# Local attention: GpSimd takes the second product quarter, the softmax division in halves, keys and values amid the output, five tiles' statistics together

## The chip, the cores and the metric

One core of one Trainium2 chip. The metric is device microseconds (us) of one execution of the whole program. The program computes two transformer-like layers; the change touches only its first stage, a windowed (local) attention with its layer norm.

The engines are named as in the profile: PE is the matrix engine (TensorE), PEld its weight loads, DVE the vector engine (VectorE), ACT the scalar engine (ScalarE), POOL is GpSimd, SP is the engine that issues most loads. Each engine runs its own instructions in order. They meet only at semaphores.

## What is computed

The stage under change is the first line of the reference, `x = x + tanh(g) * local_attention(layernorm(x), ctx)`, with this in the middle (8 heads of 8 channels, a window of 16 positions along an axis of 512, a batch of 16 rows of 64 channels):

```python
q, k, v = Wq @ x + bq, Wk @ cond + bk, Wv @ cond + bv     # pointwise over channels
k_win, v_win = windows of 16 of the padded k and v        # at every one of the 512 positions
dots = einsum('bhdt,bhdtw->bhtw', qh, k_win) * scale
attn = softmax(dots, axis=-1)                             # over the 16 positions of the window
out  = einsum('bhtw,bhdtw->bhdt', attn, v_win)
return Wo @ out + bo
```

Behind it come a routed low-rank layer, a rotary attention over 32 heads and a gated layer with 4-bit weights. They follow one after the other, each in a block of its own.

## The kernel before

The 1024 rows of x are cut in eight tiles of 128 rows by 512 columns (`NT = 8`); a tile holds two batch rows of 64 channels on the 128 partitions. `windowed_attention` writes out, engine by engine, a loop of steps `s = 0 .. 9`. Step `s` works on two or three tiles at once: the products and scores of tile `s`, the softmax and weighted values of tile `i = s - 1`, and the output of tile `s - 2`. The order of instructions on each engine is by hand; nothing plans it.

What happens to a tile, with the names used below:

- **Statistics** (`statistics`, L512 to L514, DVE): mean and variance of a row, then POOL raises the variance to the power -0.5 (`scale_of_rows`, L358), then DVE makes the normalised rows `xn` (`normalise`, L520), an operation that reads x in SBUF with the mean and the scale as per-row scalars.
- **Projections** (PE): keys and values (`keys_values`, L627) and queries (`queries`, L634). ACT adds the bias and writes `kpad`, `vpad` (L421, L426), and the queries twice, `q` in SBUF (L434) and in PSUM in place (`QB`, L435).
- **Products** (`products`, L324): q times the keys shifted by each of 16 window positions, in four quarters of four positions. DVE does quarters 0, 1, 2 from `QB` in PSUM, POOL does quarter 3 from `q` in SBUF.
- **Scores**: PE adds the products up over the 8 channels of a head (`reduce_heads(half, e)`, L649, four calls of four matmuls a tile); half 0 takes quarters 0 and 1, half 1 takes 2 and 3. ACT copies each half out (`scores_out`, L460), PE turns them so that positions are on partitions (`scores_turned`, L676).
- **Softmax**: DVE takes the maximum (L559) and subtracts it (L560), ACT does the exponential (L472), DVE the sum (L568), the reciprocal (L569) and the product with it, `att` (L572), in one instruction of 1024 columns.
- **Back**: ACT rounds `att` to its high part in two halves (`high_half`, L446), POOL subtracts for the low part (`low_half`, L369), PE turns both back (`turn_back`, L686), ACT copies out (`turned_half`, L453).
- **Values**: for each of 16 window positions PE spreads the weights over the channels (`spread_window`, L702) into a ring of three PSUM banks, and DVE multiplies by the shifted values, `r` (L610, 16 a tile). POOL adds r pairwise (L398, four a tile).
- **Output**: PE (`output`, L660 and L664) adds x and eight matmuls into a bank, ACT adds the bias and writes x (`output_out`, L440), DVE takes the new row statistics (`next_sums`, L758).

Within the 16 positions PE also does other work at fixed places: `turn_back` of the second half behind position 2, head sums behind positions 3, 7 and 9 (`HEADS_AT`), the next queries behind 11, the turn of the scores behind 12. While PE does such a block, DVE lives on what the ring of three holds. In the steps at the end (`s == NT` and later) the rows of the next layer's norm are made in between (`next_row` L765, `norm_low` L790).

## Time and profile before

| | |
|---|---|
| median of 3 runs | 1097.15 us (1096.7 to 1097.34) |
| the profiled execution's own time | 1095.16 us |
| its span in the profile | 1093.0 us |
| busy over the whole span | PE 93%, DVE 63%, POOL 50%, ACT 39% |
| the changed stage | from 0 to about 242 us |
| its DVE | 192.5 us busy of the first 25 to 245 us |
| lengths between the maxima (L559) of tiles 0 to 7 | 26.57, 25.38, 26.50, 26.52, 25.40, 26.50, 26.07 us |

A profile is one execution; its times are microseconds from the start of the span. The last row gives the pace of the loop: the maximum of the scores of a tile is the first DVE instruction of a step, and the distance from one to the next is the length of a step. The page's busy shares are means over the whole program and say little about this stage, in which other engines are busy than later on.

### The profile page before, as it was taken

Reading aid. Unit: us, or ns where it says so; the run is one execution under the profiler, and the core shown is the slowest. Engines: PE = TensorE matmul, PEld = TensorE weight load, DVE = VectorE, ACT = ScalarE, POOL = GpSimd, SP = SyncE. Lnnn points to the kernel's source line nnn. Section 1 sums busy time; section 2 is a strip of 40 time slices with the busy share of each in tenths; the row PEclk is TensorE's granted clock in tenths of the full one; section 3 lists DMA queues with packets and bytes.
Section 4 is the critical chain, followed back from the end, with each engine's and each line's share of the span. In section 5 each row is a group of like instructions: output and inputs, shape, how many; then the busy total and the mean of one; then the engine's idle time right before and its main releaser. Section 6 shows DMA issues by size and latency. Waiting matters only on the chain. (4 is left out here: it accounts for less than half of the span.)

```text
span 1093.0 us, 13751 instructions
## 1 busy us (share of the span) xinstructions
PE 1015.4 (93%) x4712; PEld 732.9 (67%) x4712; DVE 693.7 (63%) x1107; ACT 425.8 (39%) x1226; POOL 549.6 (50%) x396
## 2 busy tenths in 40 slices
PE   5688888879779999999999999999999979999998
PEld 1344443446467777777777777777777757888787
DVE  4899998878855776666667677765555552222223
ACT  3233333223214555455555454454534541212121
POOL 3566666545727667657766678653441120313021
PEclk9899999889888999999999999999999998999999
DMA  8000000002122434334433444420101005120002
GB/s 276 1 1 1 0 1 1 1 22 71 38 54 96 131 114 136 91 98 137 139 97 105 147 164 143 131 91 30 44 25 38 1 1 162 40 57 15 1 1 77
DMA packets 60964, 75.93 MB, mean 69 GB/s; under 512 B 8444, under 2 KB 44068, under 8 KB 60888
## 3 DMA queue, kind: packets, MB, share of 16 engines
q1 hardware_dynamic: 56032, 57.66, 16.7%
q0 software_dynamic: 4144, 17.04, 5.1%
q8 instruction: 38, 0.62, 0.2%
q10 hardware_dynamic: 720, 0.36, 0.1%
q14 instruction: 30, 0.25, 0.1%
HBM read 64.37 MB, written 10.68 MB: 69 GB/s over the span
## 5 line engine op out<-in xcount | busy, mean ns | idle before, releaser
L798 PE MATMUL ps<-xh,wqh 128*128 128x512 f32 (+1 forms) x432 | 176.2, 408 | 6.6 <-PEq L1289 5.1
L800 PE MATMUL ps<-xh,wql 128*128 128x512 f32 (+1 forms) x432 | 170.2, 394 | 0.0
L799 PE MATMUL ps<-xl,wqh 128*128 128x512 f32 (+1 forms) x432 | 169.2, 392 | 0.0
L1431 POOL TENSOR_TENSOR shared<-shared 128x512 f32<-128x512 f32 x64 | 87.7, 1370 | 143.2 <-DVE shared L1592 142.5
L1507 ACT ACTIVATE c_xn<-c_xn,c_mn 128x64 f32<-128x64 f32 x256 | 85.9, 337 | 90.8 <-DVE c_mn L1606 90.8
L798 PE MATMUL ps<-woh,oh 128*128 128x512 f32 x256 | 103.4, 404 | 4.3 <-DVE ol L1618 4.3
L1590 DVE TENSOR_TENSOR shared<-ps,cs 128x512 f32<-128x512 f32 x80 | 55.3, 691 | 79.7 <-PE ps L800 75.1
L398 POOL TENSOR_TENSOR r<-r 128x1024 f32<-128x1024 f32 x32 | 76.2, 2380 | 53.7 <-DVE r L610 53.6
L798 PEld LDWEIGHTS ps<-xh,wqh 128*128 128x128 f32 (+1 forms) x432 | 81.2, 188 | 31.7 <-issue 14.8
L799 PE MATMUL ps<-wol,oh 128*128 128x512 f32 x256 | 101.5, 396 | 0.0
L800 PE MATMUL ps<-woh,ol 128*128 128x512 f32 x256 | 101.3, 396 | 0.0
L800 PEld LDWEIGHTS ps<-xh,wql 128*128 128x128 f32 (+1 forms) x432 | 81.2, 188 | 18.8
L610 DVE TENSOR_TENSOR r<-ps,vpad 128x512 f32<-128x512 f32 x128 | 80.6, 684 | 18.2 <-PE ps L702 17.6
L799 PEld LDWEIGHTS ps<-xl,wqh 128*128 128x128 f32 (+1 forms) x432 | 81.5, 189 | 15.9
L1517 ACT ACTIVATE c_xn<-c_xn,c_rs 128x64 f32<-128x64 f32 x256 | 68.1, 338 | 40.4 <-DVE c_rs L1614 39.4
L1632 DVE SCALAR_TENSOR_TENSOR x<-ps,gate,x 128x512 f32<-128x512 f32 x64 | 48.0, 750 | 55.1 <-PE ps L800 54.3
L1850 POOL TENSOR_TENSOR wql<-stage,wqh 128x512 fp32r<-128x512 f32 (+1 forms) x22 | 28.5, 1314 | 104.0 <-ACT wqh L1844 104.0
L1740 PEld LDWEIGHTS ps<-shared 128*128 128x128 f32 x512 | 66.3, 193 | 10.3 <-issue 6.8
L1531 ACT ACTIVATE oh<-ps 128x512 fp32r<-128x512 f32 x64 | 37.9, 593 | 86.3 <-PE ps L1765 86.3
L1740 PE MATMUL ps<-shared 128*128 128x64 f32 x512 | 65.4, 271 | 5.0 <-POOL shared L1431 3.8
L915 DVE TENSOR_SCALAR qraw<-qraw,nib 128x344 int32<-128x344 int32 (+2 forms) x43 | 60.6, 1410 | 13.5 <-DMA qraw<-in_gate_qweight 5.4
L1618 DVE TENSOR_TENSOR ol<-ps,oh 128x512 fp32r<-128x512 f32 x64 | 44.1, 690 | 38.6 <-ACT oh L1531 36.1
(182 smaller groups left out, 2174.0 us busy)
## 6 DMA issues: line engine op xcount, KB each, us to landing
stage<-in_wq SPq DMA_DIRECT2D x16, 512.0 KB
stage<-in_wo SPq DMA_DIRECT2D x16, 512.0 KB
w_wide<-dq SPq DMA_DIRECT2D x32, 172.0 KB, 2.7
stage<-w_wide SPq DMA_DIRECT2D x20, 256.0 KB, 3.0
qraw<-in_gate_qweight SPq DMA_DIRECT2D x16, 172.0 KB
qraw<-in_up_qweight SPq DMA_DIRECT2D x16, 172.0 KB
qraw<-in_down_qweight SPq DMA_DIRECT2D x10, 256.0 KB
w_down<-dq SPq DMA_DIRECT2D x10, 256.0 KB, 2.5
```

Of the source, the lines that this page charges most:

```text
L398: pool.tensor_tensor(r2[:, 2 * m:2 * m + 2, :], r[:, w:w + 2, :], r[:, w + GW:w + GW + 2, :], ALU.add).then_inc(rsum_ready, 1)
L610: dve.tensor_tensor(r[:, w, :], RING[(2 + n) % 3], vpad[:, i % 3, w:w + D], ALU.mult)\
L798: pe.matmul(dst, lh, rh, start=(first and c == 0), stop=False)
L799: pe.matmul(dst, lh, rl, start=False, stop=False)
L800: last = pe.matmul(dst, ll, rh, start=False, stop=(final and c == chunks - 1))
L915: dve.tensor_scalar(raw, raw, g["nib"][0:rows, 0:1], 15, ALU.logical_shift_right, ALU.bitwise_and).then_inc(g["qn_ready"], 1)
L1431: pool.tensor_tensor(qT[:, h * TPH:(h + 1) * TPH, :, p - 1, :], turn(ra), turn(rb), ALU.add)\
L1507: act.activation(part, part, ACT.Exp, scale=-1.0, bias=mn[:, c % 2, u:u + 1], accum_out=sm[:, c % 2, u:u + 1]).then_inc(exp_ready, 1)
L1517: last = act.activation(pr[:, c % 2, u * C:(u + 1) * C], s[:, c % 2, u * C:(u + 1) * C], ACT.Copy, scale=rs[:, c % 2, u:u + 1])
L1590: dve.tensor_tensor(A, bank, cs[:, 0, :].unsqueeze(1).broadcast_to([P, nb, C]), ALU.mult)
L1632: dve.scalar_tensor_tensor(x[:, i, :], ps[:, WO[c % 2], :], gate[:, 1:2], x[:, i, :], ALU.mult, ALU.add)\
L1740: last = pe.matmul(dst[:, u * C:(u + 1) * C], qT[:, i, k, 2 * hp:2 * hp + 2, :].rearrange("p h t -> p (h t)"), kT[:, i * P + k * C:i * P + ...
```

## The change

In words, all of it in `windowed_attention` and the arrays that it loads:

- **Products**: POOL does quarter 1 (`POOL_PART`), DVE quarters 0, 2, 3 (`DVE_PARTS`). Head sums of half 0 now wait for DVE's first quarter and for POOL; those of half 1 for all of DVE's.
- **PE's order**: both head sums of half 0 stand around `turn_back(i, 0)`, ahead of the window positions. Behind positions 5 and 8 come those of half 1, behind 11 the turn of the scores, behind 14 the next queries. `scores_out(s, 0)` on ACT moves between the two `turned_half`.
- **Division**: `att` is made in two instructions of 512 columns, and each `high_half` waits for its own.
- **Keys and values** of the tile after next are computed inside `output`, behind its first two pairs, and no longer behind it. On ACT they, and the high halves, come ahead of `output_out`.
- **Statistics**: tile 2 ahead of the loop; tiles 3 to 7 together in step 0, with one POOL instruction for all five scales. `normalise(s + 2)` moves from behind the last DVE quarter to the place right behind the subtraction of the maximum (L560); that of tile 2 stands at the end of step 0.
- **First loads**: weights, bias and gates are one array, loaded by ACT's queue; `sel` and `spread` are one array, loaded on SP's queue with `ident` behind the first two tiles. ACT issues one load in place of five, SP one more than before. In step 0 the first value projection stands behind the first queries, and the queries of tile 1 behind the turn of the scores.

```diff
-        PART_LAST = PARTS - 1
-        HEADS_AT = {3: (0, 1), 7: (1, 0), 9: (1, 1)}
+        DVE_PARTS = (0, 2, 3)
+        POOL_PART = 1
+        HEADS_AT = {5: (1, 0), 8: (1, 1)}
...
-            sp.dma_start(w4[:, :, :], a["W4"].rearrange("p (j c) -> p j c", j=4)).then_inc(w4_landed, 16)
...
+                if i == 1:
+                    sp.dma_start(sel_spread[:, :], a["sel_spread"]).then_inc(tables_landed, 16)
+                    sp.dma_start(ident[:, :], a["ident"]).then_inc(tables_landed, 16)
...
-            scale_of_rows(0)
-            scale_of_rows(1)
+            scale_of_rows(0, 1, 1)
+            scale_of_rows(1, 2, 2)
+            scale_of_rows(2, 3, 3)
...
-                        pool.wait_ge(prod_used, 2 * s)
-                    products(pool, q[:, :], s, PART_LAST).then_inc(last_prod_ready, 1)
+                        pool.wait_ge(prod_used, 2 * s - 1)
+                    products(pool, q[:, :], s, POOL_PART).then_inc(pool_prod_ready, 1)
...
-                if s + 2 < NT:
-                    scale_of_rows(s + 2)
+                if s == 0:
+                    scale_of_rows(3, NT, 4)
...
-            act.dma_start(bias[:, :], a["bias"]).then_inc(small_landed, 16)
-            act.dma_start(graw[:, :], a["gates"].partition_broadcast(P)).then_inc(small_landed, 16)
-            act.dma_start(sel[:, :, :], a["sel"].rearrange("p (a b) -> p a b", a=2)).then_inc(tables_landed, 16)
-            act.dma_start(ident[:, :], a["ident"]).then_inc(tables_landed, 16)
-            act.dma_start(spread_f[:, :, :], a["spread"].rearrange("p (w c) -> p w c", w=GW)).then_inc(tables_landed, 16)
-            act.wait_ge(small_landed, 32)
+            act.dma_start(packed[:, :], a["W4"]).then_inc(w4_landed, 16)
+            act.wait_ge(w4_landed, 16)
...
+                if s + 1 < NT:
+                    keys(s + 1)
+                    values(s + 1)
+                if 1 <= s <= NT:
+                    high_half(i, 0)
+                    high_half(i, 1)
                 if s >= 2:
                     output_out(s - 2)
-                if s + 1 < NT:
-                    keys_values(s + 1)
                 if 1 <= s <= NT:
-                    act.wait_ge(att_ready, s)
-                    high_half(i, 0)
-                    high_half(i, 1)
...
                     turned_half(i, 0)
+                if s < NT:
+                    scores_out(s, 0)
+                if 1 <= s <= NT:
                     turned_half(i, 1)
...
+                if 1 <= s and s + 2 < NT:
+                    normalise(s + 2)
                 if s < NT:
                     part_of_products(s, 0)
...
-                    dve.tensor_tensor(att[:, :, :, :], T_win,
-                                      rs[:, :, :].unsqueeze(2).broadcast_to([P, D // P, WIN, BH]), ALU.mult)\
-                       .then_inc(att_ready, 1)
+                    for h in range(2):
+                        if s >= 2:
+                            dve.wait_ge(lo_ready, 2 * (i - 1) + h + 1)
+                        windows = slice(h * HALFW, (h + 1) * HALFW)
+                        dve.tensor_tensor(att[:, :, windows, :], T_win[:, :, windows, :],
+                                          rs[:, :, :].unsqueeze(2).broadcast_to([P, D // P, HALFW, BH]), ALU.mult)\
+                           .then_inc(att_ready, 1)
                 if s < NT:
-                    part_of_products(s, 1)
-                if s + 2 < NT:
-                    statistics(s + 2)
+                    part_of_products(s, 2)
+                if s == 0:
+                    part_of_products(s, 3)
+                    statistics(3, NT)
+                    normalise(2)
...
-                if s < NT:
-                    part_of_products(s, 2)
-                if s + 2 < NT:
-                    normalise(s + 2)
+                if 1 <= s < NT:
+                    part_of_products(s, 3)
...
                 for pair in range(WIN // 4):
+                    if pair == 2 and i + 3 < NT:
+                        keys_values(i + 3)
                     pe.wait_ge(rsum_ready, 4 * i + pair + 1)
...
-                if s + 1 < NT:
+                elif s + 1 < NT:
                     keys_values(s + 1)
...
                 if 1 <= s <= NT:
+                    if s < NT:
+                        reduce_heads(s, 0, 0)
                     turn_back(i, 0)
                     if s < NT:
-                        reduce_heads(s, 0, 0)
+                        reduce_heads(s, 0, 1)
...
-                        if n == 11 and s + 1 < NT:
+                        if n == 11 and s < NT:
+                            scores_turned(s)
+                        if n == 14 and s + 1 < NT:
                             queries(s + 1)
-                        if n == 12 and s < NT:
-                            scores_turned(s)
...
+                    scores_turned(0)
                     queries(1)
-                    scores_turned(0)
```

## Rows read from the trace of the kernel before

**Rows 1.** Stretches: length, busy PE, PEld, DVE, ACT, POOL; granted clock; DMA.

```profile
52.29:156.09 103.80, 91.34 (x385) 43.37 (x384) 95.79 (x118) 34.35 (x48) 66.57 (x32) 0.97 0.00 1
130.69:156.09 25.40, 22.20 (x97) 10.52 (x96) 23.89 (x31) 8.59 (x12) 16.65 (x8) 1.00 0.00 1
156.09:208.66 52.57, 45.68 (x187) 21.57 (x186) 45.05 (x51) 14.68 (x20) 32.13 (x14) 0.90 0.00 1
```

**Rows 2.** DVE in order of time, step 5: start, duration, instruction, idle before.

```profile
130.69 1.22 DVE L559 TENSOR_REDUCE mx<-ps 128x64 f32<-128x1024 f32 x1
...
133.09 2.28 DVE L324 TENSOR_TENSOR prod<-ps,kpad 128x2048 f32<-128x2048 f32 x1
...
137.12 1.22 DVE L572 TENSOR_TENSOR att<-ps,rs 128x1024 f32<-128x1024 f32 x1
...
140.46 0.68 DVE L512 BATCH_NORM_STATS2 stats<-x 128x6 f32<-128x512 f32 x1
...
141.46 0.68 DVE L758 BATCH_NORM_STATS2 stats<-x 128x6 f32<-128x512 f32 x1
...
144.25 0.54 DVE L520 TENSOR_SCALAR xn<-x,mv,rstd 128x512 f32<-128x512 f32 x1
144.71 2.48 DVE L610 TENSOR_TENSOR r<-ps,vpad 128x512 f32<-128x512 f32 x4
147.48 2.48 DVE L610 TENSOR_TENSOR r<-ps,vpad 128x512 f32<-128x512 f32 x4 [0.30 <-PE ps L702]
...
154.28 1.89 DVE L610 TENSOR_TENSOR r<-ps,vpad 128x512 f32<-128x512 f32 x3 [0.34 <-PE ps L702]
```

**Rows 3.** PE in order of time, from the end of step 5 into step 6.

```profile
155.41 7.03 PE L664 MATMUL ps<-r,wo_gated 128*128 128x512 f32 x16
162.28 1.88 PE L627 MATMUL ps<-ctxt,w 128*128 128x512 f32 x4
166.80 1.30 PE L686 MATMUL ps<-ident,stack 128*128 128x128 f32 x8 [2.64 <-POOL stack L369]
```

**Rows 4.** POOL in order of time, at the start of step 6.

```profile
156.25 2.35 POOL L398 TENSOR_TENSOR r<-r 128x1024 f32<-128x1024 f32 x1 [0.64 <-DVE r L610]
158.56 4.18 POOL L324 TENSOR_TENSOR prod<-q,kpad 128x2048 f32<-128x2048 f32 x1
```

**Rows 5.** DVE, then POOL, in the last steps of the stage.

```profile
217.14 0.97 DVE L765 TENSOR_SCALAR xn<-x,mv,rstd 128x512 f32<-128x512 f32 x1
...
230.31 0.54 DVE L765 TENSOR_SCALAR xn<-x,mv,rstd 128x512 f32<-128x512 f32 x1
...
216.56 1.27 POOL L369 TENSOR_TENSOR stack<-att,stack 128x512 fp32r<-128x512 f32 x1 [3.38 <-ACT stack L446]
...
217.78 1.47 POOL L369 TENSOR_TENSOR stack<-att,stack 128x512 fp32r<-128x512 f32 x1
...
230.47 2.58 POOL L398 TENSOR_TENSOR r<-r 128x1024 f32<-128x1024 f32 x1
```

**Rows 6.** DVE and POOL at one moment of the rotary stage.

```profile
495.71 2.63 DVE L915 TENSOR_SCALAR qraw<-qraw,nib 128x344 int32<-128x344 int32 x1 [0.62 <-DMA qraw<-in_up_qweight]
...
494.51 1.29 POOL L1431 TENSOR_TENSOR shared<-shared 128x512 f32<-128x512 f32 x1
495.75 2.38 POOL L226 TENSOR_TENSOR wql<-stage,wqh 128x1024 fp32r<-128x1024 f32 x1
```

**Rows 7.** The start: PE, then DVE and POOL, in order of time.

```profile
7.10 3.66 PE L627 MATMUL ps<-ctxt,w 128*128 128x512 f32 x4 [7.10 <-DMA ctxt<-in_ctx]
...
17.47 3.54 PE L649 MATMUL ps<-prod,sel 128*32 128x512 f32 x16 [3.89 <-DVE prod L324]
...
12.93 4.49 DVE L324 TENSOR_TENSOR prod<-ps,kpad 128x2048 f32<-128x2048 f32 x2 [2.71 <-ACT ps L435]
...
25.72 1.23 DVE L559 TENSOR_REDUCE mx<-ps 128x64 f32<-128x1024 f32 x1 [4.65 <-PE ps L676]
...
25.61 4.17 POOL L324 TENSOR_TENSOR prod<-q,kpad 128x2048 f32<-128x2048 f32 x1 [6.56 <-ACT q L434]
```

More of the change, by code:

```diff
@@ L354, in _, with scale_of_rows @@
             pool.wait_ge(half_set, 1)
-            def scale_of_rows(i):
-                pool.wait_ge(var_ready, i + 1)
-                pool.tensor_tensor(rstd[:, i:i + 1], veps[:, i:i + 1], mhalf[:, i:i + 1], ALU.pow).then_inc(rstd_ready, 1)
+            def scale_of_rows(first, last, groups):
+                pool.wait_ge(var_ready, groups)
+                pool.tensor_tensor(rstd[:, first:last], veps[:, first:last], mhalf[:, first:last], ALU.pow).then_inc(rstd_ready, 1)
             def next_scales(first, last, groups):
@@ L413, in _, with keys, values @@
             act.wait_ge(pad_zeroed, 2)
-            def keys_values(i):
+            def keys(i):
                 act.wait_ge(kv_done, 2 * i + 1)
                 if i >= 2:
-                    act.wait_ge(prod_ready, PART_LAST * (i - 1))
-                    act.wait_ge(last_prod_ready, i - 1)
+                    act.wait_ge(prod_ready, len(DVE_PARTS) * (i - 1))
+                    act.wait_ge(pool_prod_ready, i - 1)
                 act.activation(kpad[:, i % 2, PAD_L:PAD_L + D], RING[0], ACT.Identity, bias=bias[:, 1:2])\
                    .then_inc(kv_ready, 1)
+            def values(i):
                 act.wait_ge(kv_done, 2 * i + 2)
@@ L442, in high_half @@
             def high_half(i, h):
+                act.wait_ge(att_ready, 2 * i + h + 1)
                 if i >= 1:
@@ L460, in scores_out @@
                 act.activation(sc[:, grp, :], S, ACT.Copy).then_inc(sc_ready, 1)
-            keys_values(0)
+            keys(0)
             queries(0)
-            act.wait_ge(tables_landed, 48)
+            values(0)
+            act.wait_ge(tables_landed, 32)
             act.activation(spread[:, :, :], spread_f[:, :, :], ACT.Copy).then_inc(spread_ready, 1)
-            act.wait_ge(w4_landed, 16)
             act.activation(wo_gated[:, :], w4[:, 3, :], ACT.Copy, scale=gate[:, 0:1]).then_inc(gate_ready, 1)
@@ L493, in _ @@
                 if s < NT:
-                    scores_out(s, 0)
                     scores_out(s, 1)
@@ L508, in link, with statistics @@
                 dve.wait_ge(dve_step, chain[0])
-            def statistics(i):
-                dve.wait_ge(x_landed[i], 16)
-                link(dve.bn_stats(stats[:, i, :], x[:, i, :]))
-                link(dve.bn_aggr(mv[:, i, :], stats[:, i, :]))
-                dve.tensor_scalar(veps[:, i:i + 1], mv[:, i, 1:2], EPS, None, ALU.add).then_inc(var_ready, 1)
+            def statistics(first, last):
+                for i in range(first, last):
+                    dve.wait_ge(x_landed[i], 16)
+                    done = dve.bn_stats(stats[:, i, :], x[:, i, :])
+                link(done)
+                for i in range(first, last):
+                    done = dve.bn_aggr(mv[:, i, :], stats[:, i, :])
+                link(done)
+                dve.tensor_scalar(veps[:, first:last], mv[:, first:last, 1], EPS, None, ALU.add).then_inc(var_ready, 1)
             def normalise(i):
-                dve.wait_ge(rstd_ready, i + 1)
+                dve.wait_ge(rstd_ready, min(i, 3) + 1)
                 if i >= 2:
@@ L548, in next_row @@
                 norm_rows(dve, g, n1, xn, i)
-            statistics(0)
+            statistics(0, 1)
             normalise(0)
-            statistics(1)
+            statistics(1, 2)
             normalise(1)
+            statistics(2, 3)
             for s in range(NT + 2):
@@ L617, in _, with keys_values @@
             pe.wait_ge(w4_landed, 16)
-            def keys_values(i):
+            def keys_values(i, only=(1, 2)):
                 pe.wait_ge(ctx_landed[i], 16)
@@ L625, in keys_values @@
                     pe.wait_ge(r_ready, WIN * (i - 2))
-                for j in (1, 2):
+                for j in only:
                     pe.matmul(RING[j - 1], w4[:, j, :], ctxt[:, i, :], start=True, stop=True).then_inc(kv_done, 1)
@@ L681, in turn_back @@
                 pe.wait_ge(lo_ready, 2 * i + h + 1)
+                if h == 0:
+                    pe.wait_ge(att_ready, 2 * i + 2)
                 if h == 1:
@@ L703, in spread_window @@
                   .then_inc(spread_done, 1)
-            keys_values(0)
+            keys_values(0, only=(1,))
             queries(0)
-            pe.wait_ge(tables_landed, 48)
+            keys_values(0, only=(2,))
+            pe.wait_ge(tables_landed, 32)
             for s in range(NT + 2):
@@ L2111 @@
     }
-    arrays["W4"] = _np.concatenate([block_diagonal(i["L0_xattn_W" + n]) for n in "qkvo"], axis=1)
-    arrays["bias"] = _np.stack([_np.concatenate([i["L0_xattn_b" + n]] * BT) for n in "qkvo"], axis=1)
-    arrays["gates"] = _np.concatenate([i["g_xattn"], i["g_ffn"]])
+    bias = _np.stack([_np.concatenate([i["L0_xattn_b" + n]] * BT) for n in "qkvo"], axis=1)
+    gates = _np.broadcast_to(_np.concatenate([i["g_xattn"], i["g_ffn"]]), (P, 4))
+    arrays["W4"] = _np.concatenate([block_diagonal(i["L0_xattn_W" + n]) for n in "qkvo"] + [bias, gates], axis=1)
     for n in "qkvo":
```

33 lines of the change are left out of this document (16 added, 17 removed).

## The prediction, written before the changed kernel was run

> **What bounds the kernel now.** I read the page first, for the share of the changed stage: it ends near 242 us of a span of 1093.0, nothing behind it is edited, and the next block begins when the last one ends. So what the stage saves, the program saves. Then I cut the loop into stretches from one maximum to the next. [rows 1] show DVE busy 23.89 of the 25.40 us of step 5, PE 22.20, POOL 16.65: DVE sets the pace and PE is close behind. Steps 2 to 5 take 103.80 us, which is 2.20 more than four times 25.40. The other half of the picture is the granted clock: 1.00 in step 5, 0.97 over the four steps, 0.90 over steps 6 and 7. So the reader has two quantities to follow: what DVE does in a step, and where PE stands idle and loses its clock.
>
> DVE's order in step 5 [rows 2] gives the first. From the maximum (130.69) to the first r (144.71) pass 14.02 us without a wait; in them is a statistics block of 1.00 us (140.46 to 141.46) and a normalise of 0.46 (144.25 to 144.71). From there to the next maximum (156.09) pass 11.38 us with four gaps of 0.30, 0.30, 0.30 and 0.34: there PE was away on head sums, queries and the turn of the scores.
>
> PE's order gives the second. It ends keys and values at 164.16 and waits 2.64 us to 166.80 for POOL's low half [rows 3]. Behind that wait the clock falls in some steps, which costs those about 1.1 us (half of the 2.20 above, in two steps).
>
> **The change, part by part.**
>
> *Statistics together.* Steps 1 to 5 lose the block of 1.00 us each on DVE. It is not free: five tiles are now done in step 0, about 3.9 us (five at 0.60, the rest 0.9). It lies there in the 4.65 us in which DVE waited for the scores of tile 0 [rows 7].
>
> *Division in halves.* One instruction of 1.22 us becomes two of 512 columns. The r instructions, of that size and also from PSUM, pace at 0.60 (four in 2.48) [rows 2]: 1.20 against about 1.15, so +0.05 a step, bounds 0 and +0.2. In exchange the chain high half, low half, turn back starts 0.6 us sooner.
>
> *PE's order.* The blocks inside the 16 positions now stand three positions apart: the second half of `turn_back` behind 2, head sums behind 5 and 8, the turn of the scores behind 11, queries behind 14; the head sums that stood behind 3, next to `turn_back`, are gone from there. A block that comes alone costs 0.30 [rows 2]. One that finds the ring full behind a fresh gap should cost less, since DVE is then behind PE. I take 0.30, 0.1, 0.1 and 0.05, so 0.55 in place of 1.24 a step; bounds 0 and 1.24.
>
> *Keys and values amid the output, head sums ahead of the turn.* PE's output starts where it did or up to 0.8 us later (the queries now stand in front of the last position), so with the keys and values inside it ends at about maximum + 8.9 (it was 164.16 - 156.09 = 8.07). The head sums of half 0 follow (about 1.0: sixteen such matmuls took 3.54 at the low clock [rows 7], eight at the full one a quarter of that and a bit), to + 9.9. The first half of `att` starts at 137.12 - 130.69 = 6.43, plus 0.46 for the normalise that now stands in front: 6.9, and ends at 7.6. The high half on ACT (by r's pace, an estimate of 0.6) and the low half (1.27, the POOL row of that kind in [rows 5]) make 9.5. So PE's wait of 2.64 is gone. From 9.9 the turn, ACT's copy and a first position lead to about + 12.7. DVE gets there at 14.02 - 1.00 + 0.05 = 13.07. DVE stays the limit by 0.4 us, and the clock should stay up.
>
> *The products.* POOL keeps one quarter, of 4.18 us [rows 4], only another. It is now needed at the first head sums: it starts at 158.56 - 156.09 = 2.5 and ends at + 6.7, before + 8.9. Hidden; the margin is 2.2 us.
>
> *Steps 2 to 5:* 13.07 + 11.38 - 1.24 + 0.55 = 23.76 each, 95.0 for 103.80: **-8.8**. *Steps 6 and 7* had no statistics, and step 6 and 7 no normalise: 13.07 - 0.46 = 12.6 and 10.7 make 23.3 each, 46.6 for 52.57 [rows 1]: **-6.0**, part of it the low clock (0.90 there).
>
> *Normalise moved.* This is the edit that speaks against the change. In [rows 2] it runs at 144.25, when POOL is idle. It moves to where the first quarter of products was, maximum + 2.40 (133.09 - 130.69). There POOL is in its last pair sum, 0.16 to 2.51 behind the maximum, and goes on at once, at 2.47, to the 4.18 us quarter [rows 4]. And this kind of DVE instruction, SBUF to SBUF with per-row scalars, doesn't run beside POOL: at 217.14 it took 0.97 in place of 0.54 and ended 0.28 behind the POOL instruction (217.83), and the POOL instruction after it took 1.47 for 1.27 [rows 5]. It got in between two that followed each other without a pause. At 230.31, 0.16 before POOL's next, it took 0.54, and POOL's 2.58 for 2.35. So in steps 2 to 5 I expect it to slip in at + 2.51 and to cost what it did: +0, with 0.2 on POOL, hidden. But another of this kind, on int32, was issued 0.04 before POOL's next instruction and was held through all of that, 2.63 us [rows 6]. The Trainium skill names the resource: in "GPSIMD Engine Reference", section Specifications, GpSimd's SBUF interfaces are shared with VectorE, and DVE instructions in a two-port mode contend. It does not say who wins at the seam of two GpSimd instructions; by its rule alone the move is only a risk.
>
> In step 1 there is no seam. POOL's quarter started 0.11 before the maximum (25.61 and 25.72) with the queries computed ahead of the turn of the scores; with the two swapped it starts one turn and one pair of query matmuls later, about + 1.8. At + 2.4 it is running and holds the normalise until 1.8 + 4.2 + 0.3 = 6.3, in place of 2.9: +3.4, less 0.2 of waiting for `QB` there. Bounds 0 (the queries come so late that the normalise is first) and 3.7. The rest of step 1 gains 0.8, since most of its wait is a chain with a slow PE that DVE's 1.00 us doesn't shorten. Step 1: **+2.4**.
>
> *Start.* First matmul at 7.10, set by the load of ctx; the loads in front of it are now two large ones in place of six with three tiny-rowed ones. No row shows that load by itself, so the gain has bounds 0 and 3; I take 1.6, a first matmul at 5.5. From the first matmul to DVE's first quarter are 5.8 us (12.93) [rows 7]; two value matmuls at low clock (3.66 for four) leave this chain, so `QB` is there near 9.6. But POOL now makes the scale of tile 2 before its quarter, for which x of tile 2 must have landed and been summed: an estimate of 10.5 (9.6 if that costs nothing, 12.4 as now if it is late), its quarter done at 14.7. The head sums started at 17.47 and the maximum at 25.72, 8.25 later, in which the queries (two matmuls, near 0.9) stood before the turn. That gives a maximum at 21.5 (clock up) to 23.0; DVE's own work there, three quarters, statistics, normalise, ends at 21.3. I take 22.1: **-3.6**, bounds -1 and -4.2. ACT's four issues fewer and SP's one more lie before the first landing.
>
> *End.* Step 8 has no quarter and no queries. High halves now come before `output_out`, so x of tile 6 comes 0.6 later to DVE, and the halves 1 us sooner to PE; DVE waited 0.61 there. **0**, bounds ±0.6.
>
> Sum: -3.6 + 2.4 - 8.8 - 6.0 = -16.0 on a span of 1093.0, so 1077.0; the execution's own time is 2.16 above its span and the median of the runs 2.0 above that: 1097.15 - 16.0 = **1081.1**.
>
> **The rivals.**
>
> *It slips in everywhere,* also in step 1 (the queries late by 0.6 us, for instance by a low clock): 1081.1 - 3.2 = 1077.9. Chance 0.13.
>
> *PE's clock stays low in each step:* PE has 0.4 us left where it had more, and if it falls as in two of four steps now, the 1.1 us come back in six steps: 1081.1 + 6.6 = 1087.7. For it: PE is busy 22.2 of a step that shrinks to 23.8. Against: in [rows 3] the clock fell behind a wait of 2.64, and that wait is gone. Chance 0.12.
>
> *The normalise is held through the quarter in steps 2 to 5* (the other side). As at 495.71: from + 2.4 to 6.65 + 0.28 = 6.93, for 2.93, +4.0 a step on the engine that sets the pace, four times 16.0: 1097.1, no change. PE then waits 3 to 4 us before the turn back and may lose its clock each time, 1.1 each, up to 1101.5: slower. It decides from the point where more than all of 16.0 is lost, so where the hold meets any low clock. For it: [rows 6]; the lead here is 0.07 us, nearer to its 0.04 than to 0.16. Against: the only instructions of the same operation and shape got in. Chance 0.23.
>
> *The loop doesn't get shorter,* because the gaps only move (0.30 for each of four) and the start gains nothing: -8.8 becomes -6.0, the start 0: 1087.5, inside the range; it is counted with the second.
>
> Forecast: 0.52. What a measurement of this kernel can tell from no change is about 0.2%, 2.2 us. Faster: 0.52 + 0.13 + 0.12, and 0.02 of the held case, 0.79; same 0.10 and slower 0.11, both from it. The range goes from 1075 (start at its best, no gaps) to 1096, where only the held case is left out. The forecast's own is 1077 to 1085.
>
> **What would show it.** Normalise in steps 2 to 5 of 0.5 us behind a maximum + 2.4 and one of about 4 in step 1; held would be 4 us in each. Maxima of tiles 1 to 5 about 23.8 us apart; the first at 22. PE without a wait for POOL's low half, granted clock near 1.00 from step 2 on. Four gaps in r of 0.55 together. Wrong it is if the hold is everywhere, if the turned order leaves DVE waiting for the first position, or if the loads don't land sooner.

## The result, and the profile after

| | before | changed |
|---|---|---|
| median of 13 runs | 1095.63 us (1092.45 to 1098.02) | 1091.51 us (1088.81 to 1093.51) |
| ratio | | 0.9967, 95% interval 0.9955 to 0.9979 |
| the profiled execution's own time | 1095.16 us | 1092.63 us |
| its span | 1093.0 us | 1090.8 us |

The change gained 0.33%, some 4 us; 16.0 were forecast. The stretches of the changed kernel answer to [rows 1]: step 1, steps 2 to 5, steps 6 and 7.

```profile
22.85:49.81 26.96, 18.51 (x82) 8.47 (x81) 25.36 (x27) 8.75 (x13) 13.79 (x6) 0.81 0.01 1
49.81:161.37 111.56, 95.97 (x386) 45.35 (x385) 107.77 (x109) 35.03 (x49) 65.38 (x29) 0.92 0.00 1
161.37:206.57 45.20, 43.06 (x188) 20.02 (x187) 44.53 (x54) 14.90 (x21) 32.44 (x14) 1.00 0.00 1
```

The stage falls into two parts with opposite signs. Steps 6 and 7 take 45.20 us for 52.57, both engines are nearly full and the clock is at its upper level. Steps 2 to 5 take 111.56 for 103.80, although the statistics have left them: DVE is busy 107.77 us in them, where 95.79 were enough before. An engine that has less to do and is busy longer may be held inside an instruction; the lines below show that it is. The account of the span: start -2.87, step 1 +0.39, steps 2 to 5 +7.76, steps 6 and 7 -7.37, the rest about -0.1; together -2.2.

One step shows which instruction it is. DVE, then POOL, then PE, in order of time, step 3 of the changed kernel (answers to [rows 2 to 4]):

```profile
78.56 1.22 DVE L573 TENSOR_REDUCE mx<-ps 128x64 f32<-128x1024 f32 x1
79.81 1.23 DVE L574 TENSOR_TENSOR ps<-ps,mx 128x1024 f32<-128x1024 f32 x1
80.95 4.59 DVE L533 TENSOR_SCALAR xn<-x,mv,rstd 128x512 f32<-128x512 f32 x1
85.46 2.28 DVE L327 TENSOR_TENSOR prod<-ps,kpad 128x2048 f32<-128x2048 f32 x1
...
76.33 4.80 POOL L404 TENSOR_TENSOR r<-r 128x1024 f32<-128x1024 f32 x2 [0.16 <-DVE r L628]
81.05 4.21 POOL L327 TENSOR_TENSOR prod<-q,kpad 128x2048 f32<-128x2048 f32 x1
90.93 2.51 POOL L374 TENSOR_TENSOR stack<-att,stack 128x512 fp32r<-128x512 f32 x2 [5.67 <-ACT stack L452]
...
87.80 1.07 PE L667 MATMUL ps<-prod,sel_spread 128*32 128x512 f32 x8 [0.44 <-DVE prod L327]
92.25 0.98 PE L708 MATMUL ps<-ident,stack 128*128 128x128 f32 x7 [3.39 <-POOL stack L374]
```

A seam is a place where POOL goes from one instruction to the next without a pause, and the lead is the time from the start of the normalise's record to the start of POOL's next one. The normalise (L533) asks 0.10 us before POOL goes from its last pair sum to its quarter of products, is held through the whole quarter, and ends (85.54) 0.28 behind it (85.26). Everything behind it on DVE comes 4 us later: `att`, hence POOL's low halves, hence PE, which waits 3.39 us for them. It is so in each of steps 2 to 5 (4.54, 4.59, 4.53, 4.56) and, less, in step 1 (3.67). All eight normalises of the changed kernel, minimum, median, maximum in ns:

```profile
L533 DVE TENSOR_SCALAR xn<-x,mv,rstd x8: 545/4102/4589, 6.1 to 135.9; 128x512 f32<-128x512 f32 x8
```

The start (answers to [rows 7]): PE's first matmul came at 5.12 for 7.10, its head sums at 14.83 for 17.47.

```profile
5.12 2.04 PE L645 MATMUL ps<-ctxt,packed 128*128 128x512 f32 x2 [5.12 <-DMA ctxt<-in_ctx]
...
14.83 3.47 PE L667 MATMUL ps<-prod,sel_spread 128*32 128x512 f32 x16 [2.23 <-POOL prod L327]
19.09 1.92 PE L667 MATMUL ps<-prod,sel_spread 128*32 128x512 f32 x16 [0.79 <-ACT sc L466]
```

### The profile page after: what moved, and what is told of

It is laid out like the page before. It is cut to its first block and busy times, and to the rows that moved or that the text cites. A ratio compares the mean times of both kernels' runs of the same rounds, so it can differ in the third digit from the quotient of the medians.

```text
span 1090.8 us, 13764 instructions
## 1 busy us (share of the span) xinstructions
PE 1016.7 (93%) x4712; PEld 732.4 (67%) x4712; DVE 713.5 (65%) x1111; ACT 427.0 (39%) x1226; POOL 550.2 (50%) x392
## 5 line engine op out<-in xcount | busy, mean ns | idle before, releaser
L940 DVE TENSOR_SCALAR qraw<-qraw,nib 128x344 int32<-128x344 int32 (+2 forms) x43 | 63.6, 1480 | 14.1 <-DMA qraw<-in_gate_qweight 6.0
```

Source lines behind the costliest of these rows:

```text
L940: dve.tensor_scalar(raw, raw, g["nib"][0:rows, 0:1], 15, ALU.logical_shift_right, ALU.bitwise_and).then_inc(g["qn_ready"], 1)
```

## The experiments

"Changed" below is the changed kernel; steps are distances between maxima; "hold" is the length of a normalise in steps 2 to 5. Runs 1 to 4 stood beside a kernel before of 1095.79 us, runs 5 to 7 of 1094.84 (one run), runs 8 to 12 of 1095.41.

| run | us (runs) | ratio to before, 95% | first maximum | steps 2 to 5 | hold |
|---|---|---|---|---|---|
| changed | 1091.51 (13) | 0.9967 (0.9955 to 0.9979) | 22.85 | 28.75, 27.52, 27.47, 27.82 | 4.53 to 4.59 |
| 1 normalise back | 1066.88 (4) | 0.9746 (0.9719 to 0.9774) | 21.25 | 23.05, 23.06, 23.05, 23.40 | 0.54 |
| 2 only the normalise | 1113.14 (4) | 1.0156 (1.0134 to 1.0179) | 28.02 | 30.37, 30.49, 30.61, 30.65 | 4.53 |
| 3 POOL waits | 1067.49 (4) | 0.9736 (0.9713 to 0.9759) | 22.78 | 23.06, 23.05, 23.05, 23.39 | 0.54 |
| 4 quarter in two | 1079.24 (4) | 0.9848 (0.9818 to 0.9878) | 24.10 | 25.11, 26.07, 25.08, 26.40 | 2.58 to 2.78 |
| 5 asked 1.2 earlier | 1073.4 (1) | | 23.23 | 24.11, 24.09, 24.11, 24.44 | 1.59 to 1.61 |
| 6 quarter as a sum | 1090.12 (1) | | 21.25 | 27.96, 28.80, 27.47, 27.72 | 4.55 to 4.59 |
| 7 two, waits between | 1081.21 (1) | | 24.38 | 25.11, 26.08, 25.11, 26.39 | 2.59 to 2.78 |
| 8 division whole | 1067.68 (4) | 0.9747 (0.9722 to 0.9771) | 21.16 | 23.00 (four) | 0.54 |
| 9 keys, values behind | 1072.32 (4) | 0.9785 (0.9764 to 0.9807) | 24.10 | 24.27, 24.26, 24.27, 24.60 | 0.54 |
| 10 PE's old order | 1075.84 (4) | 0.9822 (0.98 to 0.9844) | 21.22 | 24.46, 24.44, 24.45, 24.44 | 0.54 |
| 11 asked 0.36 before the seam | 1071.47 (1) | | 21.53 | 23.29, 23.27, 23.27, 23.26 | 0.68 to 0.70 |
| 12 asked 0.22 to 0.26 before | 1073.03 (1) | | 24.23 | 23.14, 23.16, 23.14, 23.17 | 0.54 to 0.58 |

### Is it the place of the normalise? Runs 1 to 3

Run 1 is the changed kernel with the normalise back behind the last quarter:

```diff
-                if 1 <= s and s + 2 < NT:
-                    normalise(s + 2)
                 if s < NT:
                     part_of_products(s, 0)
...
                 if 1 <= s < NT:
                     part_of_products(s, 3)
+                if 1 <= s and s + 2 < NT:
+                    normalise(s + 2)
```

> The changed kernel with one thing undone: the normalise stands again behind the last quarter of products, where POOL is idle. Theory (POOL's quarter holds the normalise): it takes 0.54 us in every step; steps 2 to 5 fall from 27.47 to 28.75 us to 23.8, step 1 by some 3 us, together 4 x 4.05 + 3.1 = 19.3 us less than the changed kernel: about 1072 us, ratio to the kernel before near 0.979. Rival (the hold only fills time in which DVE would have waited for PE's chain anyway): steps stay above 26 us and the whole is within 5 us of the changed kernel.

Measured 1066.88 us, 24.6 below the changed kernel, where 19.3 were expected. The same three stretches in its trace, and the end of DVE's step 3:

```profile
21.25:44.38 23.13, 18.29 (x82) 8.50 (x81) 22.23 (x26) 8.74 (x13) 14.48 (x7) 0.85 0.05 13
44.38:136.94 92.56, 90.75 (x386) 42.48 (x385) 91.00 (x109) 35.46 (x49) 65.52 (x29) 1.00 0.00 1
136.94:182.13 45.19, 43.03 (x188) 20.03 (x187) 44.53 (x53) 14.89 (x21) 32.50 (x14) 1.00 0.00 1
```

```profile
80.05 0.54 DVE L533 TENSOR_SCALAR xn<-x,mv,rstd 128x512 f32<-128x512 f32 x1
80.50 3.68 DVE L628 TENSOR_TENSOR r<-ps,vpad 128x512 f32<-128x512 f32 x6
84.41 6.16 DVE L628 TENSOR_TENSOR r<-ps,vpad 128x512 f32<-128x512 f32 x10 [0.23 <-PE ps L724]
90.49 1.22 DVE L573 TENSOR_REDUCE mx<-ps 128x64 f32<-128x1024 f32 x1
```

Steps 2 to 5 are 19.0 us shorter than in the changed kernel, step 1 is 3.8 shorter, steps 6 and 7, which never had a normalise, are equal to 0.01. These 22.8 us are the hold and what follows from it inside the loop. The two profiled executions differ by 28.0: the first maximum came 1.6 sooner, which is PE's clock at the start (last section), and 3.6 lie behind the last maximum, where the two kernels have the same code. Behind ACT's last x alone the fourteen traces spread over 2.4 us (850.0 to 852.5), so of the runs' medians a difference of one or two us says little, and the steps say more. PE and DVE are both full, the clock is 1.00, and one gap of 0.23 is left in r.

Run 2 is the other side: the kernel before, with the normalise alone moved. The statistics had to go one tile further ahead for it, those of tile 2 into step 0.

```diff
+                if 1 <= s and s + 2 < NT:
+                    normalise(s + 2)
...
-                if s + 2 < NT:
-                    statistics(s + 2)
+                if s == 0:
+                    statistics(2)
+                if s + 3 < NT:
+                    statistics(s + 3)
...
-                if s + 2 < NT:
-                    normalise(s + 2)
+                if s == 0:
+                    normalise(2)
```

> The kernel before with one part alone: the normalise moved to behind the subtraction of the maximum (the statistics that it needs are made one tile further ahead, the same instructions in number). Theory: the place alone does it, whatever the order around it: the normalise takes 4.5 us in steps 1 to 5, steps 2 to 5 are 4 us longer each and step 1 about 3: 16 to 19 us more than the kernel before, more if PE's clock falls behind the longer wait, ratio 1.015 to 1.02. Rival (it is held only with the other edits, for instance since keys and values now run at that time): the normalise takes 0.5 to 0.6 and the time is that of before within 2 us.

Measured 1.56% slower, 17.4 us. Steps 2 to 5 are 18.3 us longer in the profile, and the first maximum comes 2.3 later, which was not followed up (two tiles' statistics now stand in step 0); steps 6 and 7 are 2.5 shorter. In step 1 the normalise finds POOL's quarter near its end and takes 1.94. The rest of the change is not needed for the hold. DVE, POOL, PE, step 2:

```profile
57.81 4.53 DVE L522 TENSOR_SCALAR xn<-x,mv,rstd 128x512 f32<-128x512 f32 x1
...
57.89 4.17 POOL L324 TENSOR_TENSOR prod<-q,kpad 128x2048 f32<-128x2048 f32 x1
...
69.59 1.97 PE L692 MATMUL ps<-ident,stack 128*128 128x128 f32 x8 [6.11 <-POOL stack L369]
```

Run 3 keeps the new place and makes POOL let it pass:

```diff
+                    if 1 <= s and s + 2 < NT:
+                        pool.wait_ge(xn_ready, s + 3)
                     products(pool, q[:, :], s, POOL_PART).then_inc(pool_prod_ready, 1)
```

> The changed kernel, with POOL made to wait for the normalised rows ahead of its quarter in steps 1 to 5, so that no POOL instruction follows the pair sum at once. Theory (what holds the normalise is that POOL goes on without a pause): it ends at the pair sum's end plus 0.28, 0.5 to 0.6 us in all, POOL's quarter starts 0.4 to 0.5 later and stays hidden: steps 2 to 5 at 23.8 us, the whole as with the normalise put back, 1072 us, ratio 0.979. Rival (this place is bad for another reason, the scales or the queries are late, or PSUM or SBUF is busy then): the normalise stays long and the whole stays near 1091 us or gets worse.

Measured 1067.49, as run 1. DVE, then POOL, step 3:

```profile
71.72 0.54 DVE L535 TENSOR_SCALAR xn<-x,mv,rstd 128x512 f32<-128x512 f32 x1
...
72.42 4.18 POOL L327 TENSOR_TENSOR prod<-q,kpad 128x2048 f32<-128x2048 f32 x1 [0.56 <-DVE xn L535]
```

POOL loses 0.56 us, which nothing waits for; DVE gets 4 back. So neither the place nor the order of DVE is at fault, only that POOL's long instruction begins first.

### When does a seam let DVE in? Runs 4 to 7, 11 and 12

Run 4 splits POOL's quarter into two instructions of two positions each, so that there is a second seam in the middle:

```diff
-                    products(pool, q[:, :], s, POOL_PART).then_inc(pool_prod_ready, 1)
+                    for e in range(2):
+                        w0 = GW * POOL_PART + 2 * e
+                        k0 = kpad[:, s % 2, w0:w0 + D]
+                        two = bass.AP(k0.tensor, k0.offset, [list(k0.ap[0]), [1, 2], [1, D]])
+                        last = pool.tensor_tensor(prod[:, w0:w0 + 2, :], q[:, :].unsqueeze(1).broadcast_to([P, 2, D]), two, ALU.mult)
+                    last.then_inc(pool_prod_ready, 1)
```

> The changed kernel with POOL's quarter as two instructions of two window positions each (same work). Theory A (DVE is let in where two POOL instructions of the same kind meet, as at 217.14 in the trace of before, and not where a sum is followed by a product): the normalise ends behind the first of the two, 2.4 us in place of 4.55, so steps 2 to 5 are 2.1 us shorter each: near 1083 us. Theory B (it is held as long as POOL has its next instruction ready): it ends behind the second, nothing changes, 1091.5 us within 1.

DVE, then POOL, step 3:

```profile
77.20 2.75 DVE L538 TENSOR_SCALAR xn<-x,mv,rstd 128x512 f32<-128x512 f32 x1
...
77.33 4.48 POOL L391 TENSOR_TENSOR prod<-q,kpad 128x1024 f32<-128x1024 f32 x2
```

Held at the first seam, let in at the second: 2.75 us is one half and the normalise. The two seams differ in three ways: the first lies between a sum and a product, POOL has waits (long fulfilled) in front of what follows it, and the normalise asks 0.13 us ahead of it, in place of 2.4. One run for each (in run 6 `products` takes the operation as an argument):

```diff
-                    products(pool, q[:, :], s, POOL_PART).then_inc(pool_prod_ready, 1)
+                    products(pool, q[:, :], s, POOL_PART, ALU.add).then_inc(pool_prod_ready, 1)   # run 6
...
                     for e in range(2):                                                             # run 7, on run 4
+                        if e == 1:
+                            pool.wait_ge(q_ready, 2 * s + 1)
+                            pool.wait_ge(kv_ready, 2 * s + 1)
...
                     link(dve.tensor_reduce(mx[:, :, :], T_win.rearrange("p b w h -> p b h w"), AX.X, ALU.max))
+                    if s + 2 < NT:                                                                 # run 5
+                        normalise(s + 2)
                     dve.tensor_tensor(T_win, T_win, mx[:, :, :].unsqueeze(2).broadcast_to([P, D // P, WIN, BH]),
```

> The changed kernel with the normalise issued one place earlier, between the maximum and its subtraction, so about 1.2 us sooner and well inside POOL's last pair sum. If it was held because it asked too late (0.1 us before the seam between pair sum and quarter), it now gets in at that seam: a normalise of about 1.5 us in steps 2 to 5, steps of about 24.3. If the seam between these two instructions doesn't let it in whenever it asks, it is held through both: 5.7 us a normalise, and steps as long as in the changed kernel or longer (27.5 to 28.5).

> The changed kernel with POOL's quarter of products computed as sums (q plus key in place of q times key; that quarter of the scores is another value, nothing else is changed), so that the pair sum and the quarter behind it are of the same operation. If a seam lets DVE in only where POOL goes on with the same operation, the normalise gets in: 0.6 to 0.8 us in steps 2 to 5, steps of 23.3 to 23.8. If it is the waits on semaphores in front of the quarter, or the place of the request, nothing changes: 4.5 us, steps of 27.5 to 28.

> The kernel with POOL's quarter in two instructions, and between the two again POOL's two waits (long fulfilled) that stand in front of the first. If the waits close the seam, the normalise is held through both halves: about 4.7 us in place of 2.7, steps of about 27.5. If only the change of operation closes it, it stays at 2.6 to 2.8 us and the steps at 25 to 26.

Run 6, DVE and POOL, step 3: a sum behind a sum holds as long.

```profile
79.03 4.59 DVE L533 TENSOR_SCALAR xn<-x,mv,rstd 128x512 f32<-128x512 f32 x1
...
79.14 4.20 POOL L327 TENSOR_TENSOR prod<-q,kpad 128x2048 f32<-128x2048 f32 x1
```

Run 7 is run 4 again to 0.05 us a step: the two waits that it repeats do nothing. (Three stand in front of the first half; in run 5 all three do, and the normalise gets in.) Run 5, step 3:

```profile
73.28 1.59 DVE L533 TENSOR_SCALAR xn<-x,mv,rstd 128x512 f32<-128x512 f32 x1
...
74.55 4.36 POOL L327 TENSOR_TENSOR prod<-q,kpad 128x2048 f32<-128x2048 f32 x1
```

The same instruction at the same seam gets in if it asks 1.27 us before POOL's next instruction. So at this seam neither the two kinds of operation nor the waits shut it out; the lead is what differs. Runs 11 and 12 look for its size by placing the normalise inside the subtraction, cut in 12 and 4 positions (run 11) or 14 and 2 (run 12):

```diff
-                    dve.tensor_tensor(T_win, T_win, mx[:, :, :].unsqueeze(2).broadcast_to([P, D // P, WIN, BH]),
-                                      ALU.subtract).then_inc(shifted, 1)
+                    CUT = 12
+                    dve.tensor_tensor(T_win[:, :, :CUT, :], T_win[:, :, :CUT, :],
+                                      mx[:, :, :].unsqueeze(2).broadcast_to([P, D // P, CUT, BH]), ALU.subtract)
+                    if s + 2 < NT:
+                        normalise(s + 2)
+                    dve.tensor_tensor(T_win[:, :, CUT:, :], T_win[:, :, CUT:, :],
+                                      mx[:, :, :].unsqueeze(2).broadcast_to([P, D // P, WIN - CUT, BH]),
+                                      ALU.subtract).then_inc(shifted, 1)
```

> The changed kernel with the subtraction of the maximum cut in 12 and 4 positions and the normalise between them, so that it asks some 0.35 us sooner than in the changed kernel: about 0.45 us before the seam between pair sum and quarter. A lead of 0.10 was held (4.5 us), leads of 0.64 and more behind a busy DVE got in. If the lead decides and 0.45 is enough: a normalise of 0.9 to 1.0 us and steps of about 24. If not: 4.9 us and steps of 28.

> The same with 14 and 2 positions: the normalise asks about 0.25 us before the seam. If the lead decides and 0.25 is enough, 0.75 us and steps of about 24; if not, 4.7 us and steps of 28. Let in here but held at 0.45, or the lead explaining neither, would speak against the lead as the cause.

Run 11, then run 12, step 3 of each, DVE and POOL:

```profile
74.46 0.68 DVE L533 TENSOR_SCALAR xn<-x,mv,rstd 128x512 f32<-128x512 f32 x1
...
74.82 4.36 POOL L327 TENSOR_TENSOR prod<-q,kpad 128x2048 f32<-128x2048 f32 x1
```

```profile
76.54 0.58 DVE L533 TENSOR_SCALAR xn<-x,mv,rstd 128x512 f32<-128x512 f32 x1
...
76.79 4.37 POOL L327 TENSOR_TENSOR prod<-q,kpad 128x2048 f32<-128x2048 f32 x1
```

Leads of 0.22 to 0.26 and of 0.36 to 0.37 get in, in four steps each; leads of 0.07 to 0.15 are held, in four steps each of the changed kernel, run 2 and run 6 and at the first seam of runs 4 and 7. In both runs step 1 keeps its hold (3.93 and 3.80), since there POOL's quarter is already running.

### What are the other edits worth? Runs 8 to 10

Each takes one edit out of run 1. Run 8 makes `att` whole again:

```diff
-                    for h in range(2):
-                        if s >= 2:
-                            dve.wait_ge(lo_ready, 2 * (i - 1) + h + 1)
-                        windows = slice(h * HALFW, (h + 1) * HALFW)
...
+                    if s >= 2:
+                        dve.wait_ge(lo_ready, 2 * i)
+                    dve.tensor_tensor(att[:, :, :, :], T_win,
+                                      rs[:, :, :].unsqueeze(2).broadcast_to([P, D // P, WIN, BH]), ALU.mult)\
+                       .then_inc(att_ready, 1)
```

> The kernel with the normalise put back (1066.9 us, steps of 23.05), with att made in one instruction again. If the halves matter, PE waits for the turn back 0.6 us longer and DVE for the first position: steps of 23.3 to 23.6, 1069 to 1071. If DVE alone sets the pace, the step is 0.06 shorter and the time the same within 1 us.

Measured 1067.68 (run 1: 1066.88), which the runs can't tell apart, with steps of 23.00 for 23.05. The halves gain nothing in the step once keys and values lie amid the output, and cost their 0.05.

Run 9 puts keys and values behind the output again, on PE and on ACT:

```diff
-                    if pair == 2 and i + 3 < NT:
-                        keys_values(i + 3)
...
-                elif s + 1 < NT:
+                if s + 1 < NT:
                     keys_values(s + 1)
...
+                if s >= 2:
+                    output_out(s - 2)
                 if s + 1 < NT:
                     keys(s + 1)
```

> The kernel with the normalise put back, with keys and values computed behind the output again, and ACT's order of output, keys, values and high halves as before. PE's work is the same, but it can't do keys and values while it waits for the last pair sums, and the low half comes later: I expect a wait of 1 to 2 us at the turn back, with DVE waiting 0.5 to 1 us for the first position: steps of 23.5 to 24, 1070 to 1073. If DVE alone sets the pace, nothing changes (1067).

PE, then DVE, step 4 of run 9:

```profile
108.35 1.09 PE L706 MATMUL ps<-ident,stack 128*128 128x128 f32 x8 [1.65 <-POOL stack L374]
...
111.21 3.68 DVE L628 TENSOR_TENSOR r<-ps,vpad 128x512 f32<-128x512 f32 x6 [1.12 <-PE ps L722]
```

PE waits 1.65 us for the low half and DVE 1.12 for the first position; a step takes 1.2 more. The time, 1072.32, and PE's wait are as expected; DVE's wait and the step of 24.27 are a little above what was.

Run 10 puts PE's old order back inside and ahead of the 16 positions:

```diff
-        HEADS_AT = {5: (1, 0), 8: (1, 1)}
+        HEADS_AT = {3: (0, 1), 7: (1, 0), 9: (1, 1)}
...
-                    if s < NT:
-                        reduce_heads(s, 0, 0)
                     turn_back(i, 0)
                     if s < NT:
-                        reduce_heads(s, 0, 1)
+                        reduce_heads(s, 0, 0)
```

Queries behind 11, the turn of the scores behind 12 and ACT's `scores_out(s, 0)` go back too.

> The kernel with the normalise put back, with PE's order around the 16 positions as before: half 0 of the head sums behind turn back and behind position 3, half 1 behind 7 and 9, queries behind 11, turn of the scores behind 12, and ACT's copies of the scores at the end. The gaps in r come back (1.24 in place of 0.23 a step) and PE waits at the turn back with nothing to do: steps of 24.1 to 24.7, 1074 to 1079, between this and the kernel before. If the new order is worth nothing, 1067.

DVE's r, step 4 of run 10:

```profile
108.50 2.48 DVE L626 TENSOR_TENSOR r<-ps,vpad 128x512 f32<-128x512 f32 x4
111.27 2.49 DVE L626 TENSOR_TENSOR r<-ps,vpad 128x512 f32<-128x512 f32 x4 [0.29 <-PE ps L722]
114.06 1.29 DVE L626 TENSOR_TENSOR r<-ps,vpad 128x512 f32<-128x512 f32 x2 [0.30 <-PE ps L722]
115.65 2.08 DVE L626 TENSOR_TENSOR r<-ps,vpad 128x512 f32<-128x512 f32 x3 [0.31 <-PE ps L722]
118.08 1.89 DVE L626 TENSOR_TENSOR r<-ps,vpad 128x512 f32<-128x512 f32 x3 [0.34 <-PE ps L722]
```

The four gaps of [rows 2] are back, 1.24 us, and the chain of r takes 11.38 where run 1 needs 9.99 (80.50 to 90.49). PE waits 1.12 for the low half (at 104.61), as expected, but DVE doesn't wait for it. The step is 24.45 for 23.05: the whole 1.4 lies in the chain of r, and from the maximum to the first r (95.43 to 108.50) it is still 13.07.

No run takes out by itself the statistics that left steps 1 to 5, POOL's other quarter or the first loads; what they are worth is argued from the profile only.

## Why the prediction was wrong

The step that failed is "So in steps 2 to 5 I expect it to slip in at + 2.51 and to cost what it did: +0". It didn't slip in; it was held through POOL's quarter, the rival with a chance of 0.23, at the price that the rival gave: 4.55 less 0.54 is 4.0 a step, 16.0 in four. PE's wait of 3 to 4 us came with it (3.39), and so did the lower clock (0.92). Runs 1 and 3 show that removing the hold alone gives 24 us, 22.8 and 22.5 of them in steps 1 to 5; run 2 shows that moving the normalise costs 17.4 without the rest of the change. The argument weighed its two witnesses by kind of operation. [rows 5] had a lead of 0.64 before the next POOL instruction (217.14 to 217.78) and got in, [rows 6] one of 0.04 and did not; the request here was worked out at 0.07, and came at 0.07 to 0.12. Runs 5, 11 and 12, against the changed kernel, show that the lead decides here. "Nearer to its 0.04 than to 0.16" stood in the text. The row with 0.16 (230.31) is weaker than it looked: POOL's pair sum before it ended at 230.45 and the next began at 230.47, but that next one needs the r that DVE had only just finished. [rows 6] is a doubtful witness too. It is an instruction that a DMA had just released, and eight others of its kind in the trace before were held past a seam with leads of 0.17 to 1.95. One of them, with 0.87:

```profile
388.75 4.36 DVE L915 TENSOR_SCALAR qraw<-qraw,nib 128x344 int32<-128x344 int32 x1 [0.90 <-DMA qraw<-in_gate_qweight]
...
389.62 2.40 POOL L226 TENSOR_TENSOR wol<-stage,woh 128x1024 fp32r<-128x1024 f32 x1
```

So the 0.23 for a hold had no seam of the same kind with a short lead behind it, and neither had the 0.52 against. The text ahead of the prediction says that engines meet only at semaphores; DVE and POOL also meet here, and this meeting decided the result.

The Trainium skill has the rule, on a page that the prediction didn't use: "SBUF — State Buffer", section "SBUF: two separate sides", says that VectorE (in a two-port mode, or with two inputs in SBUF against a GpSimd instruction that reads SBUF) and GpSimd take their shared ports as a lock, that whichever starts first has it for its whole instruction and the other blocks. The trace agrees with the length: the normalise ends 0.28 behind the quarter. What counts as first at a seam no page says; here a lead of 0.22 was enough and 0.15 too short.

The other terms, in the prediction's order:

- *Start, -3.6.* -2.87 in the profile, inside its bounds (-1 and -4.2). The first matmul came at 5.12 (5.5 forecast) and the head sums at 14.83 (14.7). Most of the rest is PE's clock, below: in the traces where the head sums ran at the upper level the first maximum came at 21.2 to 21.5, up to 4.6 sooner than before, which is beyond the bound.
- *Step 1, +2.4.* +0.39. The hold was there, 3.67 in place of 0.54 (+3.1 for +3.4); the rest of the step gained 2.7 where I gave it 0.8. Run 3, without a hold, has 23.49 for 26.57.
- *Maximum to first r, 13.07.* Right: run 3, which is the forecast's own order, has 69.33 to 82.40, 13.07.
- *The gaps, 0.55 for 1.24.* Too dear, and the chain of r behind them too: 9.98 for 10.69. One gap of 0.23 is left; each gap that goes also takes the restart of the instruction behind it, 0.68 for 0.60, with it, and the three that took 2.08 for 1.89 (run 10 shows them) are gone. So the step without a hold is 23.05 where 23.76 was forecast.
- *Steps 6 and 7, -6.0.* -7.37, for the same 0.7 a step. These two are the only ones in which the forecast's mechanism ran undisturbed, and they came out at 22.60 for 23.3.
- *Division in halves.* +0.05 is right (run 8: 23.00 for 23.05); that the chain starts sooner is not needed there.
- *Keys and values amid the output.* PE's wait is gone, as worked out; worth 1.2 us a step beside the other edits (run 9), PE's order 1.4 (run 10).
- *End, 0.* About -0.2 up to ACT's last x.

Put together, steps 2 to 5 of the changed kernel are four times 23.76, less 2.8 for the cheaper chain of r, plus 16.0 for the hold, plus 3.3: 111.6. Of the 3.3, 0.35 is a longer step 5 that run 1 has too (23.40). The rest goes with the late `att`: PE waits 3.39 for the low half, the clock in the four steps is 0.92, and DVE is idle 3.8 us in them for 1.6 in run 1. How it divides between waits and clock was not measured apart. The rival's 1097.1 came out too high mainly because it stood on the forecast's base, with steps 2 to 7 too dear by 4.2 and step 1 by 2.0, and because the kernel before measured 1095.63 in the runs beside the changed one, for 1097.15. That the time lies inside the range is owed to its upper end, which was drawn to take in most of the held case, and not to the forecast's mechanism.

The gain of steps 2 to 5 was thus not hidden or lost to contention of transfers: it was there (run 1, 11.2 us against before in these steps) and was given back within the same step. Runs 1, 3 and 8 beat both kernels, by 2.5 to 2.6% against before; between the three the runs tell no difference. In run 1 the normalise stands where POOL is idle, so no lead has to be kept.

## What to carry to other kernels

A short DVE instruction from SBUF to SBUF with per-row scalars belongs where POOL is idle, or POOL has to wait for it; put just ahead of a long POOL instruction it costs that instruction's length on DVE. Before moving such an instruction, take from the trace how long before POOL's next start it would ask, and treat a margin of some tenths of a us as none: the edit that moves it will also move the lead. Where several edits are made together, look at steps that lack one of them: steps 6 and 7 have no normalise (and no statistics, before or after), and their gain pointed at it before any experiment.

## What the hardware did that was not expected

**The lead.** At a seam into POOL's quarter, a normalise right behind a busy DVE got in when its record began 0.22 us or more before POOL's next (12 of 12), and was held when it was 0.15 or less (20 of 20); neither the kind of operation nor fulfilled waits changed it. When it got in, POOL's quarter took 4.36 for 4.17. Between 0.15 and 0.22 lie only seams of another kind, where POOL's next instruction needs what DVE has just finished. There the lead is always 0.16 or 0.17, and the normalise always gets in, in all fourteen traces. In the changed kernel:

```profile
215.98 0.15 DVE L556 TENSOR_SCALAR veps<-mv 128x1 f32<-128x1 f32 x1
216.06 0.55 DVE L790 TENSOR_SCALAR xn<-x,mv,rstd 128x512 f32<-128x512 f32 x1
...
216.22 0.81 POOL L368 TENSOR_TENSOR rstd<-veps,mhalf 128x1 f32<-128x1 f32 x1
```

Whether 0.16 would be enough in front of the quarter was not tried.

**An exception that stays open.** Later in the changed kernel, in-place int32 instructions with a per-row scalar were held with longer leads. One that a DMA had just released asked 0.90 before POOL's next instruction and was held past two seams, until POOL paused:

```profile
386.50 4.38 DVE L940 TENSOR_SCALAR qraw<-qraw,nib 128x344 int32<-128x344 int32 x1 [0.88 <-DMA qraw<-in_gate_qweight]
...
387.40 2.40 POOL L226 TENSOR_TENSOR wol<-stage,woh 128x1024 fp32r<-128x1024 f32 x1
389.77 0.92 POOL L958 TENSOR_TENSOR dq<-dq,sz 128x344 f32<-128x344 f32 x1
390.77 0.91 POOL L966 TENSOR_TENSOR dq<-dq,sz 128x344 f32<-128x344 f32 x1
```

Another at 440.32, not behind a wait, got in at a seam 1.30 later. The fourteen traces divide cleanly: in each, eight of these instructions that DVE had waited for (0.75 us or more, for a DMA) met a seam 0.17 us or more behind their start, and all were held until POOL paused for 0.08 us; the 24 that followed a busy DVE and met a seam, all with a lead of 1.30, got in there. So the lead counts, as far as shown, for an instruction that follows a busy DVE. Whether it is DVE's idle time or the release by a semaphore that matters was not tried.

**The clock in the first microseconds.** The first maximum came at about 21.3, 23.0 or 24.2 in kernels whose start is alike. The difference is the head sums of tile 0. PE in run 1, then in run 9:

```profile
14.76 1.92 PE L667 MATMUL ps<-prod,sel_spread 128*32 128x512 f32 x16 [1.91 <-POOL prod L327]
17.48 1.92 PE L667 MATMUL ps<-prod,sel_spread 128*32 128x512 f32 x16 [0.80 <-ACT sc L466]
```

```profile
14.85 2.98 PE L667 MATMUL ps<-prod,sel_spread 128*32 128x512 f32 x16 [2.01 <-POOL prod L327]
18.62 3.64 PE L667 MATMUL ps<-prod,sel_spread 128*32 128x512 f32 x16 [0.79 <-ACT sc L466]
```

Sixteen take 1.92 us at 2.4 GHz (granted clock 1.00 in both groups of run 1) and 3.64 at 1.2 (0.50 in run 9's second group; 0.62 in its first). In the twelve traces with this start, the five in which PE had stood idle 1.42 to 1.91 us ahead of them ran both groups at the upper level; the seven with 2.01 to 2.48 ran one or both of them at the lower, and their first maximum came 1.2 us later or more. What set that idle time, a few tenths in the work before, was not followed up. It may be part of the spread of a kernel's runs, which one trace a kernel can't show: those of run 1 go from 1064.55 to 1070.3, at a mean granted clock of 0.984 down to 0.978.
